# Normalising the first four tiles of two feed forwards in the attention program ahead of them

### What is the reference?

```python
# layer 1 (heads = 20, C = 320, FF = 1280); layer 2 has the same form
h = attention(layer_norm(x, ln2_g, ln2_b), ctx, Wq2, Wk2, Wv2, Wo2, bo2, heads)
x = x + h
x = x + geglu_ff(layer_norm(x, ln3_g, ln3_b), Wff1, bff1, Wff2, bff2)

def layer_norm(x, g, b, eps=1e-05):
    mu = jnp.mean(x, axis=-1, keepdims=True)
    var = jnp.var(x, axis=-1, keepdims=True)
    return (x - mu) * jax.lax.rsqrt(var + eps) * g + b

def geglu_ff(x, W1, b1, W2, b2):
    a, g = jnp.split(x @ W1 + b1, 2, axis=-1)
    return a * jax.nn.gelu(g) @ W2 + b2
```

### What was edited?

`FirstTiles` does normalise, turn, scale and shift of tiles 0 to 3 of layer 1's feed forward inside the program of the attention's values (`rounded_values`), with a lag of 8; the roots there come in two parts, of tiles 0 to 3 and of 4 to 7. `AheadTiles` does the same for all four tiles of layer 2's feed forward inside `cross_attention`, with a lag of 6, with one PSUM bank, and with the inverse roots by GpSimd's `pow`, one tile at a time. The feed forwards skip that work, `hT` lives with the weights, and gain and shift are loaded against a semaphore of their own.

```diff
+    def some_roots(self, act, first, end):
+        nc = self.nc
+        act.wait_ge(self.gathered, end)
+        act.activation(nc.rstd[:, first:end], nc.meanvar[:, first:end, 1], ACT.Sqrt, bias=nc.eps[:]).then_inc(self.rooted, 1)
...
+class FirstTiles:
...
+    def normalise(self, dve):
+        nc = self.nc
+
+        def step(n, k, j):
+            if n == 0:
+                self.statistics.some_inverses(dve, 0, FIRST_TILES, 1).then_inc(self.inverted, 1)
+                dve.wait_ge(self.inverted, 1)
+            if n >= FIRST_TILES:
+                return
+            if n >= 2:
+                dve.wait_ge(self.turned, n - 1)
+            x = nc.X[:, n, :]
+            for out, src in ((self.xn[:, j, 0:D], x), (self.xn[:, j, D:DP], x[:, 2 * P:D])):
+                last = dve.tensor_scalar(out, src, nc.meanvar[:, n, 0:1], nc.rstd[:, n:n + 1], ALU.subtract, ALU.mult)
+            last.then_inc(self.normed, 1)
+        return step
+
+    def turn(self, pe):
+        def step(n, k, j):
+            if n >= FIRST_TILES:
+                return
+            pe.wait_ge(self.normed, n + 1)
+            if n >= 2:
+                pe.wait_ge(self.made, n - 1)
+            for m in range(3):
+                last = self.nc.tensor.transpose(self.ps_t[:, j, m * P:(m + 1) * P], self.xn[:, j, m * P:(m + 1) * P],
+                                                self.nc.ident[:])
+            last.then_inc(self.turned, 1)
+        return step
+
+    def affine(self, act):
+        w = self.weights
+
+        def step(n, k, j):
+            if n >= FIRST_TILES:
+                return
+            if n == 0:
+                act.wait_ge(w.cols_loaded, w.cols_total)
+            act.wait_ge(self.turned, n + 1)
+            for m in range(3):
+                last = act.activation(w.hT[:, 0, m, n * P:(n + 1) * P], self.ps_t[:, j, m * P:(m + 1) * P],
+                                      ACT.Identity, scale=w.gain[:, m:m + 1], bias=w.shift[:, m:m + 1])
+            last.then_inc(self.made, 1)
+        return step
+
+class AheadTiles(FirstTiles):
...
+    def roots(self, pool, tiles):
+        nc = self.nc
+        pool.memset(self.exponent[:], -0.5).then_inc(self.centred, 1)
+        for n in range(tiles):
+            pool.wait_ge(self.statistics.gathered, n + 1)
+            pool.tensor_tensor(nc.rstd[:, n:n + 1], nc.meanvar[:, n, 1:2], nc.eps[:], ALU.add).then_inc(self.centred, 1)
+            pool.wait_ge(self.centred, n + 2)
+            pool.tensor_tensor(nc.rstd[:, n:n + 1], nc.rstd[:, n:n + 1], self.exponent[:], ALU.pow).then_inc(self.inverted, 1)
...
+    def turn(self, pe):
+        def step(n, k, j):
+            pe.wait_ge(self.normed, n + 1)
+            if n:
+                pe.wait_ge(self.made, n)
+            for m in range(3):
+                last = self.nc.tensor.transpose(self.bank[:, m * P:(m + 1) * P], self.xn[:, j, m * P:(m + 1) * P],
+                                                self.nc.ident[:])
...
@@ feed_forward
-        for i in range(CT):
+        for i in range(CT - ready_tiles):
             prepare(0, i, 0)
...
+            if prepared:
+                act.sem_inc(made, ready_tiles)
             ready(nc, act, gelu)
...
@@ cross_attention
+    ahead = AheadTiles(nc, st, following, statistics, nx.ps_t) if following is not None else None
...
             pipeline(NO, [(weigh, 0)])
+            if ahead:
+                ahead.roots(pool, NO)
...
-            pipeline(NO, [(scores, 2), (e_turn_rest, 4), (queries, 1), (turn, 0), (pv, 4), (out_product, 5), (e_turn, 3)])
+            steps = [(scores, 2), (e_turn_rest, 4), (queries, 1), (turn, 0), (pv, 4), (out_product, 5), (e_turn, 3)]
+            pipeline(NO, steps + [(ahead.turn(pe), 6)] if ahead else steps)
...
-            pipeline(NO, [(e_copy_rest, 4), (q_copy, 1), (nx.affine(act, q_made, 0), 0), (exp, 2),
-                          (tail.scalar_step(act), 4), (e_copy, 3)])
-            if statistics is not None:
-                statistics.roots(act)
+            steps = [(e_copy_rest, 4), (q_copy, 1), (nx.affine(act, q_made, 0), 0), (exp, 2), (tail.scalar_step(act), 4), (e_copy, 3)]
+            pipeline(NO, steps + [(ahead.affine(act), 6)] if ahead else steps)
...
             steps = [(nx.normalise(dve), 0), (centre, 2), (total_of, 2), (add, 5)]
-            pipeline(NO, steps if statistics is None else steps + [(stat, 5)])
-            if statistics is not None:
-                statistics.invert(dve)
+            pipeline(NO, steps + [(stat, 5), (ahead.normalise(dve), 6)] if ahead else steps)
...
@@ rounded_values
-    statistics = Statistics(nc, st, TB)
+    statistics, AHEAD = Statistics(nc, st, TB), 4 + FIRST_TILES
...
-            pipeline(TB, [(quantise_w, 0), (add, 3), (stat, 4)])
-            statistics.invert(dve)
+            pipeline(TB, [(quantise_w, 0), (first.normalise(dve), AHEAD), (add, 3), (stat, 4)])
+            statistics.some_inverses(dve, FIRST_TILES, TB, 2)
...
-            pipeline(TB, [(turn, 1), (pv, 2), (wo, 3)])
+            pipeline(TB, [(turn, 1), (pv, 2), (wo, 3), (first.turn(pe), AHEAD)])
...
-            pipeline(TB, [(tail.scalar_step(act), 3), (copy, 1)])
-            statistics.roots(act)
+            affine = first.affine(act)
+
+            def roots_and_affine(n, k, j):
+                if n == 0:
+                    statistics.some_roots(act, 0, FIRST_TILES)
+                affine(n, k, j)
+            ready(nc, act, ACT.Sqrt)
+            pipeline(TB, [(tail.scalar_step(act), 3), (copy, 1), (roots_and_affine, AHEAD)])
+            statistics.some_roots(act, FIRST_TILES, TB)
```

More of the change, by code:

```diff
@@ L494, in roots, with some_inverses @@
     def roots(self, act):
[L495 to L498, removed]
-    def invert(self, dve):
-        nc, count = self.nc, self.count
-        dve.wait_ge(self.rooted, 1)
-        dve.reciprocal(nc.rstd[:, 0:count], nc.rstd[:, 0:count])
+        ready(self.nc, act, ACT.Sqrt)
+        self.some_roots(act, 0, self.count)
+    def some_roots(self, act, first, end):
+        nc = self.nc
+        act.wait_ge(self.gathered, end)
+        act.activation(nc.rstd[:, first:end], nc.meanvar[:, first:end, 1], ACT.Sqrt, bias=nc.eps[:]).then_inc(self.rooted, 1)
+    def invert(self, dve):
+        self.some_inverses(dve, 0, self.count, 1)
+    def some_inverses(self, dve, first, end, rooted):
+        nc = self.nc
+        dve.wait_ge(self.rooted, rooted)
+        return dve.reciprocal(nc.rstd[:, first:end], nc.rstd[:, first:end])
 class Normed:
@@ L1895, in probability_step, with __init__ @@
     return tensor, vector, found
+FIRST_TILES = 4
+class FirstTiles:
+    def __init__(self, nc, st, weights, statistics):
+        self.nc, self.weights, self.statistics = nc, weights, statistics
+        self.xn, self.ps_t = st.sb("first_xn", [P, 2, DP]), st.ps("first_ps_t", [P, 2, 512])
+        self.inverted, self.normed, self.turned, self.made = (st.sem("first_" + s) for s in (
+            "inverted", "normed", "turned", "made"))
+    def normalise(self, dve):
[38 more added lines that the diff above has]
+        return step
@@ new lines, with __init__, normalise, step @@
+class AheadTiles(FirstTiles):
+    def __init__(self, nc, st, weights, statistics, bank):
+        self.nc, self.weights, self.statistics = nc, weights, statistics
+        self.xn, self.bank = st.sb("ahead_xn", [P, 2, DP]), bank
+        self.exponent = st.sb("exponent", [P, 1])
+        self.centred, self.inverted, self.normed, self.turned, self.made = (st.sem("ahead_" + s) for s in (
+            "centred", "inverted", "normed", "turned", "made"))
+    def roots(self, pool, tiles):
+        nc = self.nc
+        pool.memset(self.exponent[:], -0.5).then_inc(self.centred, 1)
[4 more added lines that the diff above has]
+            pool.tensor_tensor(nc.rstd[:, n:n + 1], nc.rstd[:, n:n + 1], self.exponent[:], ALU.pow).then_inc(self.inverted, 1)
+    def normalise(self, dve):
+        nc = self.nc
+        def step(n, k, j):
+            dve.wait_ge(self.inverted, n + 1)
+            if n >= 2:
+                dve.wait_ge(self.turned, n - 1)
+            x = nc.X[:, n, :]
+            for out, src in ((self.xn[:, j, 0:D], x), (self.xn[:, j, D:DP], x[:, 2 * P:D])):
+                last = dve.tensor_scalar(out, src, nc.meanvar[:, n, 0:1], nc.rstd[:, n:n + 1], ALU.subtract, ALU.mult)
+            last.then_inc(self.normed, 1)
+        return step
+    def turn(self, pe):
+        def step(n, k, j):
+            pe.wait_ge(self.normed, n + 1)
[4 more added lines that the diff above has]
+                                                self.nc.ident[:])
+            last.then_inc(self.turned, 1)
+        return step
+    def affine(self, act):
+        w = self.weights
+        def step(n, k, j):
+            if n == 0:
+                act.wait_ge(w.cols_loaded, w.cols_total)
+            act.wait_ge(self.turned, n + 1)
+            for m in range(3):
```

(32 more changed lines are left out.)

### What did one profiled run look like?

How to read it: one execution, slowest core, us unless ns; L and a number is a source line. 1 busy time by engine, 2 the same in 40 slices (tenths; PEclk the granted TensorE clock), 3 DMA queues, 4 the chain that set the end, 5 groups by cost and what they waited for, 6 DMA issues and landing times. The chain is left out here.

```text
span 2422.3 us, 25918 instructions; the slowest of 8 cores (2400.5 to 2422.3 us)
## 1 busy us (share of the span) xinstructions
PE 1886.2 (78%) x8468; PEld 762.2 (31%) x8468; DVE 1808.5 (75%) x2479; ACT 1756.0 (72%) x2680; POOL 549.3 (23%) x622
## 2 busy tenths in 40 slices
PE   8979966676666655547889999999864998797796
PEld 5544421111111101001123434344512347322544
DVE  3663379999999999997779999899698112685413
ACT  3324459999999989998999999999695212266412
POOL 2331142111111103201003021030794002221203
PEclk9997879989999989998999999999867999899899
DMA  6103021111121111302222222221103000611400
GB/s 181 39 17 109 0 67 37 43 40 31 39 44 31 39 29 32 52 1 43 36 37 36 41 49 41 58 37 32 34 0 94 21 1 6 131 30 31 101 1 12
DMA packets 56866, 103.21 MB, mean 43 GB/s; under 512 B 11541, under 2 KB 43349, under 8 KB 51765
## 3 DMA queue, kind: packets, MB, share of 16 engines
q1 hardware_dynamic: 55787, 100.70, 19.0%
q10 hardware_dynamic: 944, 0.84, 0.1%
HBM read 72.93 MB, written 20.61 MB: 39 GB/s over the span
## 5 line engine op out<-in xcount | busy, mean ns | idle before, releaser
L1142 DVE TENSOR_REDUCE s1r_ntops<-s1m_ps_rows 128x1 f32<-128x1024 f32 x640 | 727.8, 1223 | 5.6 <-PE s1m_ps_rows L1099 5.1
L1170 ACT ACTIVATE s1m_ps_rows<-s1m_ps_rows,s1r_ntops 128x1024 f32<-128x1024 f32 x640 | 696.4, 1088 | 25.1 <-DVE s1r_ntops L1142 24.5
L1099 PE MATMUL s1m_ps_rows<-s1m_mks,s1m_mqs 128*128 128x512 bf16 x1280 | 402.6, 405 | 275.7 <-ACT s1m_ps_rows L1170 253.7
L1634 ACT ACTIVATE s1a_w<-s1a_ps_keys 128x1024 f32<-128x1024 f32 x640 | 592.5, 1118 | 12.2 <-PE s1a_ps_keys L1494 11.0
L1679 DVE TENSOR_SCALAR s1a_wq<-s1a_w 128x1024 bf16<-128x1024 f32 x640 | 440.9, 713 | 68.5 <-ACT s1a_w L1634 65.1
L1494 PE MATMUL s1a_ps_keys<-s_arena 128*128 128x512 bf16 x1280 | 374.0, 385 | 27.7 <-ACT s1a_w L1634 21.4
L1099 PEld LDWEIGHTS s1m_ps_rows<-s1m_mks,s1m_mqs 128*128 128x128 bf16 x1280 | 78.0, 99 | 599.3 <-ACT s1m_ps_rows L1170 554.4
L1494 PEld LDWEIGHTS s1a_ps_keys<-s_arena 128*128 128x128 bf16 x1280 | 91.3, 98 | 186.9 <-ACT s1a_w L1634 114.2
L1508 PE MATMUL s1a_ps_z<-s1a_wq,s1a_vs 128*32 128x512 bf16 x1280 | 128.0, 390 | 27.1 <-DVE s1a_zs L1685 16.8
L1170 ACT ACTIVATION_READ_ACCUMULATOR s1m_ps_rows<-s1m_ps_rows,s1r_ntops 128x1 f32 x640 | 123.3, 193 | 0.0
L3088 DVE TENSOR_REDUCE s2a_halves<-s2a_ps_m 128x1 f32<-128x512 f32 x160 | 99.6, 684 | 29.2 <-PE s2a_ps_m L2948 28.3
(11 more groups left out here) (362 smaller groups left out, 2952.8 us busy)
## 6 DMA issues: line engine op xcount, KB each, us to landing
s_arena<-ints SPq DMA_DIRECT2D x40, 384.0 KB, 11.6
s1m_mks<-ints SPq DMA_DIRECT2D x20, 384.0 KB, 7.0
ints<-s1m_stage SPq DMA_DIRECT2D x10, 768.0 KB, 8.6
s1m_mqs<-ints SPq DMA_DIRECT2D x19, 384.0 KB, 5.6
s1x_X<-in_x_dram SPq DMA_DIRECT2D x4, 1280.0 KB, 17.1
x<-s1x_X SPq DMA_DIRECT2D x4, 1280.0 KB, 12.1
rows<-s1a_zs SPq DMA_DIRECT2D x76, 64.0 KB, 5.1
s_arena<-in_xT_dram SPq DMA_DIRECT2D x16, 256.0 KB, 2.6
```

Of the source, the lines that this page charges most:

```text
L1099: last = nc.tensor.matmul(ps[:, q % RING, c * 512:(c + 1) * 512], qs[n % 2][:, h, t * P:(t + 1) * P], ks[n % 2][:, h, c * 512:(c + 1) * 51 ...
L1142: dve.tensor_reduce(ntops[:, m:m + 1], ps[:, place[m] % RING, :], AX_X, ALU.max, negate=True).then_inc(topped, 1)
L1170: act.activation(ps[:, q % RING, :], ps[:, q % RING, :], ACT.Exp, bias=ntops[:, n:n + 1], accum_out=sums[:, n:n + 1]).then_inc(exped, 1)
L1634: act.activation(w[:, n % 4, :], ps_s[:, n % SB, :], ACT.Exp).then_inc(exped, 1)
```

### How long did it take before?

| what | us |
|---|---|
| time before, median of 3 runs | 2406.88 (2405.7 to 2539.03) |
| the profiled execution's own time | 2424.07 |
| its span on the slowest core (core 5) | 2422.3 |
| the spans of its eight cores | 2400.5 to 2422.3 |
| PE, DVE, ACT, POOL busy | 1886.2, 1808.5, 1756.0, 549.3 |
| granted clock, 1876 to 1890 us | 0.76 |
| granted clock, 2290 to 2300 us | 0.57 |

### What did the forecast say?

The prediction took a chain through three engines, not a busy engine, as the bound where the change acts. Losses of 0.6 us in layer 1 and 1.0 us in layer 2 made 1.6 us on 2406.9: 2408 us, range 2399 to 2414.

### Did it help?

The edit cost 0.89% of the run time.

| | us |
|---|---|
| kernel before, median of 20 runs | 2406.68 |
| kernel after, median of 20 runs | 2436.61 (2409.03 to 2539.70) |
| ratio after / before | 1.0089, 95% interval 1.0067 to 1.0112 |
| the profiled execution of after | 2436.11 (span 2434.3, core 6) |

The kernel became slower by 0.9%, far outside the forecast range. The ratio is that of the means of the executions compared, 2429.0 and 2407.8 us. The 14 fall into two groups: four at 2409.03 to 2411.25 us, and ten at 2431.94 to 2440.65 us, mean 2436.5. In each of the ten, one or two pairs of neighbouring cores are some 14 to 33 us behind the rest (cores 6 and 7 in eight, 0 and 1 in four, 4 and 5 in one). Of the 16 before, 15 are at 2405.63 to 2408.60 and one at 2426.29.

What follows compares the result with a forecast made beforehand.

Steps and rivals of the forecast that it cites:

- the two stretches ahead of the feed forwards: From the inverted roots to the first product up: 6.5 us in layer 1, 6.6 us in layer 2, 13.1 us in all.
- ScalarE's copy of z for tile 6: Layer 1's attention: it stands behind the scaling of tile 0 and moves from 1867.60 to about 1870.8 us.
- the last product: Layer 1's attention: tile 7's copy stands behind the scaling of tile 1, so this product moves from 1871.72 to near 1876.5 us.
- the program's end: Layer 1's attention: tiles 2 and 3 follow the last product, so it ends near 1882.4 us, 6.5 us later than before.
- layer 2 term: Cross attention: engine order and one bank move the first product up from 2293.38 to about 2294.4 us, 1.0 us lost.
- The 0.6 us of layer 1: Loss before layer 1's feed forward: the first product up starts near 1883 us, where it was 1882.41.
- The rival: In both layers the added waits overlap the tail's waits for the single output bank: up to 9 us saved, 2398 us.
- The chances: For the whole kernel's time: faster by over 2% 0.01, within 2% 0.98, slower by over 2% 0.01.

Runs made afterwards that it cites:

- layer 2's part alone: Only layer 2's part of the change, layer 1 in the order of the kernel before: 2413.68 us, 1.0018; on another chip 2410.84 us, 1.0007.

### Why was the prediction wrong?

**The main cause of the measured 0.9%** is a fall of TensorE's clock in the first feed forward. The prediction's sum had no term for it: it counted what the change does to the two stretches ahead of the feed forwards, and took the feed forward itself as unchanged, without a reason. That is the step that failed. In the trace of the change the first feed forward took 167.5 and 167.8 us on two cores instead of 140.0, at a granted clock of 0.81 instead of 1.00, and in ten of fourteen executions of the change one or two pairs of cores ended 14 to 33 us late (only one of the ten has a trace; the others' mean clocks are lower on the late cores in the same way). Their mean is 2436.5 us against 2410.2 of the other four. With all 14 at 2410.2 the mean would be 18.8 us lower (10/14 x 26.3); that is 18.8 of the 21.2 us between the means, 2429.0 and 2407.8. That the clock costs these 28 us is shown: the products are the same, TensorE is busy throughout the stage on every core, and the 160 products down take 52.3 us from the first start to the last at 0.81 and 42.9 us at 1.00, a factor of 1.22 where 1/0.81 is 1.23. What makes it fall is not shown. In that measurement it came with the change (10 of 14, against 1 of 16 executions of the kernel before above 2409 us); repeated on two chips, the change had cores behind in one execution of 10 and one of 8, and by no more than 18 us. The change does two things to the opening of that feed forward: the products start without the four turnings ahead of them, and the load of the next weights falls on the rising clock. Neither, nor both together, brings a core down every time: six cores of the same execution open it so and stay at 1.00, one of them with 298 and 286 GB/s on its rising clock. The load moved onto the rising clock in the kernel before brought no fall in the trace either. It stays open whether the change makes such falls frequent only on some chips, and by which of the two.

The range of 2399 to 2414 us held the time of the change where no pair fell: 2409 to 2411 us in the first measurement, medians 2411.36 and 2413.56 in the repeats. It had no case for such a fall, though the profile of the kernel before carried a sign of it: its own slowest pair, cores 4 and 5, ended at 2421.4 and 2422.3 us where the others ended at 2400.5 to 2405.4, and stood at a granted clock of 0.81 from 200 to 300 us.

**What of the change is removed and where it goes: right.** The prediction said that 6.5 us of preparation leave each layer's feed forward but that in-order engines give it all back in the attention. They did. In layer 1, with the two traces laid together at the start of the attention's values, ScalarE's copy of z for tile 6 came at 1869.9 us (1870.8 forecast), the last product at 1876.8 (1876.5 forecast), the program's end at 1883.6 (1882.4 forecast). That the last product hits within 0.3 us is in part luck: the product ahead of it, counted at 1.85 us, took 3.55 us on that core because the clock had fallen, so the rest of the round was counted about that much too long.

**The sum: its layer 2 term was sized too small.** The loss forecast as 1.0 us in layer 2 was 3.6 us (48.4 to 52.0). The 0.6 us of layer 1 was 1.0 us between the first two traces (43.2 to 44.2, with the cores scattered over 2 us), and 0.3 and 0.5 us against a kernel with layer 2's part alone on the same chip, so that term held. The step that failed in layer 2 is that every product was counted at the 1.85 us it took before. With tile work between them, TensorE waited 1.0 to 1.9 us between pieces of half a microsecond, its clock fell to 1.2 GHz, and the output products took 2.93 and 3.05 us, the product with v 1.44 instead of 0.85. In a repeat the same stretch took 52.5 us. With the waits filled by turns of the identity that nobody reads, the products took 1.88 and 1.78 us and the stretch 49.6 us: 2.9 us were the clock, and about 1.2 us over the 48.4 of before (0.7 to 1.5 by two other traces) were the order, which is what the prediction had counted (1.0). With layer 2's part alone the time was already 1.0018 and 1.0007 of the kernel before, and 1.0024 and 1.0023 with the whole change.

**The rival** (waits that overlap, 2398 us) did not happen: the shortest execution of the change took 2409.03 us.

**The chances.** The time stayed within 2%, which had 0.98; the direction, slower, was forecast, and the intervals of the two repeats lie above 1 as well (1.0008 to 1.0040 and 1.0013 to 1.0034).

### What carries over to other kernels?

Work moved ahead into a program of in-order engines is placed at a step of each engine's list, and whatever stands behind it there waits for the slowest link of its round through three engines; write that round out for each tile before believing in the gain. When the move thins out TensorE's work, price the products behind it at 1.2 GHz, not at the duration they had: here that was 2.9 of the 4.1 us lost in layer 2, more than the order itself. Where cores run a long stage with TensorE fully busy, look at every core's clock in every execution, and repeat the measurement on another chip before a difference of 1% is put down to the code.

### What did the hardware show that was not expected?

A granted clock of 0.81 on two cores of a die, from 1871 us to the end of the stage at 2031, while the other two cores of that die ran the same stage at 1.00 (core 5: 361 products in 120 us, core 6: 282). The Trainium skill, page "TensorE: Matmul & The Clock Gate", section "Seeing it yourself", describes a peak-current limiter that takes the whole die to 13/16 of the clock once three of its four cores run dense matmuls. The level agrees, 0.81. The reach and the condition do not: in the trace before all eight cores ran that stage with TensorE fully busy at 1.00, once it was under way, and in the trace after a pair fell alone. The measurement decides. The same level stood on cores 4 and 5 in the trace before, from 200 to 300 us, here core 4 (length and busy us, then granted clock, DMA share and GB/s):

```profile
200.00:300.00 100.00, 100.00 (x264) 41.42 (x263) 30.84 (x50) 43.65 (x104) 11.22 (x48) 0.81 0.00 0
```

They came to layer 1's values at 1837.7 and 1839.5 us, the other six at 1816.5 to 1820.0.

A root by GpSimd's power of one column took 0.55 to 0.60 us, with 0.19 to 0.31 us for the sum ahead of it. For one tile that is less than the table load of 1.28 us that ScalarE no longer makes for its square root, for all four tiles it is more. VectorE waited 0.48 us for the last power, and the turning behind that waited for ScalarE, so little of it can have reached the path.
